# The feed-forward's shift by a token made by DMA copies within SBUF, in a transformer stack on one core

**Profile.** The page is one execution under the profiler, slowest core; times in us unless marked ns, Lnnn a source line. Parts: engine busy times, 40 slices in busy tenths (PEclk is TensorE's granted clock), DMA queues, the critical chain, the costliest instruction groups (busy, mean ns, idle before and its releaser), DMA issues. The chain is left out here.

```text
span 2281.3 us, 52279 instructions
## 1 busy us (share of the span) xinstructions
PE 1855.1 (81%) x18512; PEld 924.3 (41%) x18512; DVE 1688.7 (74%) x3042; ACT 1277.9 (56%) x1850; POOL 919.9 (40%) x913
## 2 busy tenths in 40 slices
PE   5754888888888888888855888988988988988886
PEld 3530222222222222222223555655655655655654
DVE  4743777767776776777745988977887888877883
ACT  4411665666666665666643656655655655655652
POOL 0002111111111111111015976766776776775770
PEclk9955999989999999999976999999999999999998
DMA  1002323232323232222104333332332332332330
GB/s 35 1 17 56 60 57 62 57 60 56 61 56 60 56 61 56 53 54 48 21 3 121 85 114 85 95 97 77 92 109 77 94 107 77 96 105 68 96 85 10
DMA packets 88745, 152.83 MB, mean 67 GB/s; under 512 B 16819, under 2 KB 51669, under 8 KB 84693
## 3 DMA queue, kind: packets, MB, share of 16 engines
q1 hardware_dynamic: 86421, 149.04, 26.6%
q10 hardware_dynamic: 2112, 0.94, 0.2%
HBM read 98.03 MB, written 51.12 MB: 65 GB/s over the span
## 5 line engine op out<-in xcount | busy, mean ns | idle before, releaser
L899 DVE TENSOR_REDUCE ENM<-PM 128x1 f32<-128x512 f32 x1024 | 657.9, 685 | 252.3 <-PE PM L722 243.8
L819 ACT ACTIVATE EPT<-PA 128x1024 f32<-128x1024 f32 x512 | 512.4, 1021 | 217.4 <-PE PA L734 135.3
L722 PE MATMUL PM<-EKX,EQX 48*128 48x512 bf16 x1024 | 354.6, 400 | 104.4 <-DVE ENM L899 83.7
L1293 POOL TENSOR_TENSOR DRN<-DRN,DHALF 128x8 f32<-128x8 f32 x192 | 354.4, 1846 | 0.0
L1291 POOL TENSOR_TENSOR DQR<-DR 128x512 f32<-128x512 f32 x192 | 253.9, 1323 | 240.6 <-DVE DR L1582 240.6
L642 POOL CAST ENMP<-ENM 128x16 bf16<-128x16 f32 x64 | 12.7, 198 | 782.3 <-DVE ENM L899 782.3
L744 PE MATMUL PV<-EPT,EVP 128*32 128x512 f32 x2048 | 284.4, 628 | 0.8 <-ACT EPT L819 0.8
L722 PEld LDWEIGHTS PM<-EKX,EQX 48*128 48x128 bf16 x1024 | 85.6, 94 | 480.3 <-DVE ENM L899 394.0
L734 PE MATMUL PA<-EQX,EKX 51*128 51x512 bf16 x1024 | 254.1, 396 | 27.2 <-DMA EQX<-EROWS 14.2
L1337 PE MATMUL PM<-DWQKV,DXS 128*128 128x512 f32 x384 | 215.2, 643 | 30.0 <-ACT DRAW L1499 17.5
L1580 DVE TENSOR_TENSOR DR<-DRAW,DTAB 128x512 f32<-128x512 f32 x192 | 184.1, 959 | 32.7 <-DVE Y L1612 11.3
(11 more groups left out here) (209 smaller groups left out, 2894.5 us busy)
## 6 DMA issues: line engine op xcount, KB each, us to landing
DV<-d_vpark SPq DMA_DIRECT2D x192, 256.0 KB, 5.0
d_vpark<-DVT SPq DMA_DIRECT2D x48, 512.0 KB, 2.6
e_park<-EPARTS SPq DMA_DIRECT2D x64, 192.0 KB, 2.9
EQX<-e_park SPq DMA_DIRECT2D x32, 384.0 KB, 5.5
EKX<-e_park SPq DMA_DIRECT2D x32, 384.0 KB, 9.0
DWQKV<-in_WqkvR SPq DMA_DIRECT2D x6, 1536.0 KB, 9.5
e_park<-EPARTS SPq DMA_DIRECT2D x64, 128.0 KB, 2.7
e_park<-EPARTS SPq DMA_DIRECT2D x64, 64.0 KB, 2.1
```

Of the source, the lines that this page charges most:

```text
L722: pe.matmul(PM[:, r, :], lhsT=QX[64 * r:64 * r + KQ, b, hp, t * 128:(t + 1) * 128], rhs=KX[64 * r:64 * r + KQ, b, hp, :], start=True, stop ...
L819: s_.activation(PT[:, kt, pair * 2 * S:(pair + 1) * 2 * S], PA[:, 2 * pair:2 * pair + 2, :].rearrange("p a b -> p (a b)"), ACT.Exp, scale= ...
L899: v.tensor_reduce(NM[:, g % 2, t, j, 0:1], PM[:, r, :], AX.X, ALU.max, negate=True).then_inc(maxed, 1)
L1293: g.tensor_tensor(rn, rn, HALF[:, 0:8], ALU.pow).then_inc(rooted.sem, 1)
```

**Old kernel.**

- time, median of 3: 2277.97 us (2277.52 to 2278.49)
- profiled execution, time: 2283.22 us
- its span: 2281.3 us
- mean granted clock of TensorE: 0.925
- PE busy: 1855.1 us (81%)
- DVE busy: 1688.7 us (74%)
- ACT busy: 1277.9 us (56%)
- POOL busy: 919.9 us (40%)

**Reference program.**

```python
def shift_tokens(t):
    a, s = jnp.split(t, 2, -1)
    s = jnp.pad(s, ((0, 0), (1, 0), (0, 0)))[:, :-1]
    return jnp.concatenate([a, s], -1)

def ffn_layer(x, g, bln, W1, b1, W2, b2):
    mu = x.mean(-1, keepdims=True)
    var = ((x - mu) ** 2).mean(-1, keepdims=True)
    xn = (x - mu) / jnp.sqrt(var + 1e-05) * g + bln
    hg = xn @ W1 + b1
    a, gate = jnp.split(hg, 2, -1)
    return a * jax.nn.gelu(gate, approximate=False) @ W2 + b2

for i in range(DEPTH):          # 6
    x = attn_layer(shift_tokens(x), Wqkv[i], q_scale[i], k_scale[i], Wo[i]) + x   # 16 heads, windows of 32
    x = ffn_layer(shift_tokens(x), ln_g[i], ln_b[i], W1[i], b1[i], W2[i], b2[i]) + x
```

**Change tried.** Both turns and the ScalarE copy are gone. SyncE issues three DMAs per sequence from `Y` into a new tile `YS` in SBUF: the lower 64 features as they are, the upper 64 one partition on, and the last partition of each tile to the first partition of the next. Each row is 256 B. The copies are at place (7, 1) in SyncE's list, behind a wait for the last tile's attention and for the readers of the sequence before. VectorE waits for the copies, where it waited for `PV`, and reads `YS` in `f1b` and `f1c`. `PV` is no longer used by the shift, `XS` only by the attention's own shift. GpSimd clears `YS` once.

```diff
 BATCH_PLACES = {
     ("shift", None): {"tensor": (0, 4), "scalar": (0, 4), "gpsimd": (0, 4)},
-    ("f1a", None): {"tensor": (7, 12), "scalar": (7, 6)},
-    ("f1b", None): {"tensor": (7, 17), "vector": (7, 4), "gpsimd": (7, 26)},
+    ("f1b", None): {"sync": (7, 1), "vector": (7, 4), "gpsimd": (7, 26)},
     ("f1c", None): {"vector": (7, 31.5)},
...
+        YS = m.sb("DYS", [128, TB, E])
...
-        pv = bank("pv", lambda name, n: [(name, n)] if name in ("shift", "out", "f1a", "f1b", "f2", "f4") else [])
+        pv = bank("pv", lambda name, n: [(name, n)] if name in ("shift", "out", "f2", "f4") else [])
...
+                def move_rows(layer, b):
+
+                    sp.wait_ge(added.sem, added.at(layer, b * TB + TB - 1))
+                    sp.sem_inc(sp_passed, 1)
+                    if not (isinstance(layer, int) and layer == 0 and b == 0):
+                        sp.wait_ge(xl_made.sem, xl_made.at(layer, b - 1))
+                        sp.sem_inc(sp_passed, 1)
+                    at, h = b * TB, E // 2
+                    for dst, src in ((YS[:, :, 0:h], Y[:, at:at + TB, 0:h]), (YS[1:128, :, h:E], Y[0:127, at:at + TB, h:E]),
+                                     (YS[0:1, 1:TB, h:E], Y[127:128, at:at + TB - 1, h:E])):
+                        sp.dma_start(dst, src).then_inc(y_moved, 16)
...
-                    elif name == "f1a":
-                        wait(added, n * TB + TB - 1)
-                        turn_batch(name, n, lambda t: Y[:, n * TB + t, :])
-                    elif name == "f1b":
-                        pe.wait_ge(xs.drained, xs.number(layer, ("f1a", n)))
-                        turn_batch(name, n, lambda t: XS[:, n, W + t * 128:W + (t + 1) * 128])
...
-                    elif name == "f1a":
-                        shift(n)
...
                     elif name == "f1b":
-                        stands(pv, (name, n))
+                        dve.wait_ge(y_moved, (layer * B + n) * 48 + 48)
+                        dve.sem_inc(dve_passed, 1)
                         for t in range(TB):
-                            ins = v.bn_stats(m.ST[:, t, :], PV[:, t * 128:(t + 1) * 128])
+                            ins = v.bn_stats(m.ST[:, t, :], YS[:, t, :])
...
-                            ins = v.tensor_scalar(XL[:, t, :], PV[:, t * 128:(t + 1) * 128], m.MV[:, t, 0:1], m.RSTD[:, t:t + 1],
+                            ins = v.tensor_scalar(XL[:, t, :], YS[:, t, :], m.MV[:, t, 0:1], m.RSTD[:, t:t + 1],
                                                   ALU.subtract, ALU.mult)
-                        ins.then_inc(pv.drained, 1)
-                        drained(pv, ("f1b", n))
-                        dve.sem_inc(xl_made.sem, 1)
+                        ins.then_inc(xl_made.sem, 1)
```

More of the change, by code:

```diff
@@ L1147, in stage_d @@
         sp_passed, zeroed, vparked, vloaded = m.sem("d_sp_passed"), m.sem("d_zeroed"), m.sem("d_vparked"), m.sem("d_vloaded")
+        y_moved = m.sem("d_y_moved")
         pe_passed, pool_passed, dve_passed = m.sem("d_pe_passed"), m.sem("d_pool_passed"), m.sem("d_dve_passed")
@@ L1174, in stage_d @@
         added = ev("added", NT)
-        xs = bank("xs", lambda name, n: [(name, n)] if name in ("shift", "f1a") else [])
+        xs = bank("xs", lambda name, n: [(name, n)] if name == "shift" else [])
         xl_made, xlt_out = ev("xl_made", B), ev("xlt_out", B)
@@ L1230, in piece @@
                         vin(layer, n)
+                    elif name == "f1b":
+                        move_rows(layer, n)
                     elif name == "early" and nxt is not None:
@@ L1268, in _ @@
                 g = nc.gpsimd
-                g.memset(HALF[:, :], -0.5).then_inc(padded, 1)
+                g.memset(HALF[:, :], -0.5)
+                g.memset(YS[:, :, :], 0.0).then_inc(padded, 1)
                 g.memset(XS[:, :, :], 0.0).then_inc(padded, 1)
```

**Forecast.** No engine is full in the last stage; hand-overs between PE and DVE bound it. The freed bank's 15 to 18 us less 4 us for copies gave net 13 us: 2264 us, range 2250 to 2283.

**Outcome.** New time over old: 1.015, so slower.

| | before | after |
|---|---|---|
| time, median | 2277.74 us (2274.3 to 2278.49, 4 runs) | 2313.2 us (2303.81 to 2319.81, 4 runs) |
| span of the profiled execution | 2281.3 us | 2306.8 us |
| mean granted clock of TensorE | 0.925 | 0.914 |

The ratio is 1.015, with a 95% interval of 1.012 to 1.0179: 1.5% slower, and outside the range of 2250 to 2283 us.

A forecast was written before the change was run, and what follows sets the result against it.

The forecast's parts named there:

- when the copies land: Feed-forward shift, each half: about 1.5 us of issue, then 5.4 us to land as for V loads; first half just in time.
- The order in the queue: SyncE's queue: copies issued behind the V loads, which hold it to 1674.8 us (first half) and 1584.0 us (second).
- the 4 us: Second halves: statistics about 1 us late for copies, six times, partly inside 10.9 us already waited; 4 us subtracted.
- The strongest way to the other side: Copies of 256 B rows on shared rings take 9 us; 48 us standing against 17 saved, about 2309 us; slower 0.14.
- the bank: PV freed early for the next output projections: 2.5 to 3 us of DVE time back in six layers, 15 to 18 us.
- the shorter chain itself: Turns and ACT copies removed per half, a 2.7 us chain standing twelve times; DVE busy meanwhile, so almost nothing counted.

**Why the prediction was wrong.**

**The main cause.** VectorE waits 42.2 us for the copies in place of 10.9 us for the turns on TensorE, because the copy of the upper halves covers 127 partitions in one DMA and moves at 17 GB/s, on about one of 16 DMA engines. Issued as 112 and 15 partitions, with the same rows of 256 B, the copies moved at 172 GB/s; the waits fell to 4.5 us and the kernel took 2274.59 us instead of 2313.2.

**The step that failed: when the copies land.** The prediction took 1.5 us of issue for the three copies and then 5.4 us to land, the time of the V loads, 6.9 us in all, and subtracted 4 us for standing. Measured, the issue alone took 8.0 us and the whole 10.2 to 10.4 us in the middle of the stage, where VectorE comes for the rows after 7.0 to 7.9 us. It stood 2.4 to 2.6 us in each first half, 3.3 to 3.5 us in each second half, and 10.5 us in the last, where it has nothing else to do. The V loads have 32 partitions per DMA; their landing time said nothing of a copy of 127. With the split the whole came within 4.3 us, less than the estimate. By the Trainium skill, page "DMA: Bandwidth & Descriptors", section "Why a DMA increments its semaphore by 16 and not by 1", 127 has no divisor up to 16 but one and such a DMA gets one engine; the DMA share of 0.08 and the 17 GB/s agree.

**The order in the queue was wrong as well.** The prediction let the copies start behind the V loads, at 1584.0 us in the second half it read, and took its loss from that. In the kernel they are ahead of the V loads: in one second sequence they start at 1758.36 us and the V loads at 1766.64 us. Started like that, copies of 6.9 us would have been in time for VectorE in mid-stage (7.0 to 7.9 us), so the 4 us had no ground; it was the landing time that brought the loss. The prediction also set its loss in part against the 10.9 us of waiting for the turns. Those lay in two first halves (4.01 and 3.60 us) and in the last sequence (3.29 us), not in the second halves in mid-stage.

**The long issue was not foreseen either.** The copy of one partition and 0.8 KB took 6.47 us to issue. It is not slow itself: placed first, all three copies issued in 2.27 us, and the V load behind them took 6.24 us. Issue time in this queue is paid by the DMA that follows the slow one.

**The strongest way to the other side named the outcome, not its mechanism.** It gave about 2309 us, by 9 us of landing, and blamed many rows of 256 B on shared rings. The time was 2313.2 us, but the same rows in two DMAs were quick, so their size was not the cause. It also expected 3 and 5 us of standing per half, where there were about 2.5 and 3.4 us in mid-stage and 10.5 us in the last sequence, and it left out the slower reads of the normalised rows (below). That its sum came so near is in part luck.

**Right: the bank.** The prediction said that a free PSUM bank gives VectorE 15 to 18 us of waiting for output projections back. Those waits fell from 42.1 to 22.3 us. With the copies left out and VectorE reading `Y` itself, so that the shift is not made, those waits were 22.7 us and the kernel took 2265.08 us against 2278.93, 13.9 us less.

**Where the rest of that gain went.** In that kernel the waits for output projections and for the turns fell by 30.2 us together (42.1 to 22.7 and 10.9 to 0.1), and the time by 13.9. Two terms were missing from the sum. First, the normalised rows read from SBUF took 553 ns on average instead of 403, 7.3 us more over the stage; with the copies left out it was the same. Second, TensorE's clock. With the quick copies VectorE did not stand in mid-stage, and yet after the second halves' statistics TensorE was granted 0.57 to 0.89 where the kernel before had 0.98 to 1.00; after the first halves' it was 0.87 to 1.00 against 0.82 to 0.92. The low clock in the second halves does not come from the copies: with them left out it was 0.57 to 0.79, and TensorE idled 4.26 to 4.62 us before a product for which it had idled 0.30 to 2.05 us before the change. What this costs was not isolated.

**Not shown: little from the shorter chain itself.** The prediction counted almost nothing for the turns' chain of 2.7 us, as it stood beside other work of VectorE. In most halves it did, but in three VectorE waited for it, 10.9 us in all, and these waits are gone with it (0.1 us with the copies left out). Taking the chain away without the bank was not tried, so how the 13.9 us divide between the two is open.

**What the clock did to the loss.** In one second half of the slow kernel TensorE idled 8.16 us, some 4.6 us of it also there without copies, and in the 16 us from the statistics on its clock was 0.50, the lower level of 1.2 GHz, where it had 1.00 before the change. By the Trainium skill, page "TensorE: Matmul & The Clock Gate", section "What's actually happening", a clock gate sets the rate by how busy the array has recently been; that row agrees. But it is at most a small part of the loss. With the copies left out the clock was as low there and the kernel took 2265.08 us. With VectorE's statistics placed one chunk later the clock after the second halves stayed low (0.59 to 0.79), the copies stayed slow, and the kernel still took only 2279.65 us. Time came back nearly as waits went: 33.6 us for 28.0 us of waiting there, 38.6 for 37.7 us with the split copy.

**What to carry to other kernels.**

Before a DMA is costed from another's landing time, compare the number of partitions it covers: a shift by one partition makes 127 out of 128, and 112 plus 15 cost one issue more and took the whole from 10.3 to 4.3 us. When a small DMA shows a long issue, look at the one ahead of it in the queue. And ask how long after the first issue the reader comes (7.0 to 7.9 us here): moving the reader one chunk later gave back 33.6 us, making the copy quick 38.6 us. Last, look at the clock also when work is taken away: with the turns and the copies both left out, TensorE idled longer at one place than with the turns and its clock there was 0.57 to 0.79 in place of 0.98 to 1.00.

**What was not expected of the hardware.**

The normalised rows of a second sequence, read from `PV` before the change and from `YS` after it, beside GpSimd's work at that moment. Before:

```profile
1771.27 1.26 POOL L1291 TENSOR_TENSOR DQR<-DR 128x512 f32<-128x512 f32 x1
1771.34 1.37 DVE L1630 TENSOR_SCALAR XN<-PV,MV,RSTD 128x128 f32<-128x128 f32 x4 [1.38 <-POOL RSTD L1301]
```

After:

```profile
1779.67 1.27 POOL L1307 TENSOR_TENSOR DQR<-DR 128x512 f32<-128x512 f32 x1
1779.74 2.05 DVE L1639 TENSOR_SCALAR XN<-DYS,MV,RSTD 128x128 f32<-128x128 f32 x4 [1.38 <-POOL RSTD L1317]
```

The instructions of that line over the stage (minimum, median, maximum ns), after:

```profile
L1639 DVE TENSOR_SCALAR XN<-DYS,MV,RSTD x48: 330/335/1296, 1354.9 to 2285.5; 128x128 f32<-128x128 f32 x48
```

From SBUF the typical instruction is quicker, 335 ns against 402 from PSUM, but some take up to 1296 ns, as long as GpSimd's 1.27 us addition that starts just ahead of the group. From PSUM none of the 48 took over 411 ns, beside the same addition. The Trainium skill, page "SBUF — State Buffer", section "SBUF: two separate sides", says that VectorE in some of its modes and GpSimd share a pair of ports as an exclusive lock, so that one blocks for the other's whole instruction; the 1296 ns fit that, and no run here isolates it. What is shown is that the move from PSUM to SBUF, meant to free a bank, made these reads 7.3 us longer over the stage, with copies or without; that VectorE stood behind GpSimd is the likely reason, not a shown one.
